# Normed rows of the output stage on ScalarE, their offset on GpSimd

### What is the reference?

```python
mu = O.mean(axis=-1, keepdims=True)
var = O.var(axis=-1, keepdims=True)
Y = (O - mu) / jnp.sqrt(var + GN_EPS) * gn_gamma + gn_beta
W = jax.nn.relu(x @ wg_w)
return W * Y @ wo_w          # added to x by the caller
```

### Which lines change?

ACT writes `yn` as row * rstd + offset, with offset = -mean * rstd. POOL makes the offset with two more small operations per group, and its loop over groups is unrolled. ACT writes the rows of group 0 ahead of the split of the weights, and those of group g + 1 between the first and the second scaled tile of group g. DVE keeps the statistics, and waits for the rows of the group before ahead of the new mean and variance.

```diff
@@ gpsimd
+            def factors(g):
+
+                norm.on_pool(pool, g)
+                pool.tensor_scalar(minus_mean[:, :], norm.meanvar[:, :, 0], -1.0, None, ALU.mult).then_inc(mean_turned, 1)
+                pool.wait_ge(norm.rstd_ready, g + 1)
+                pool.wait_ge(mean_turned, g + 1)
+                pool.tensor_tensor(offset[:, :], minus_mean[:, :], norm.rstd[:, :], ALU.mult).then_inc(offset_ready, 1)
+
             norm.pool_start(pool)
-            norm.on_pool(pool, 0)
+            factors(0)
             split.on_pool(pool, range(len(split.parts)))
-            norm.on_pool(pool, 1)
-            with pool.Fori(2, NG) as g:
-                norm.on_pool(pool, g)
+            for g in range(1, NG):
+                factors(g)
@@ scalar
-            split.on_scalar(act, range(len(split.parts)))
-            act.wait_ge(small_loaded, 16)
-
...
+            def rows(g):
+                act.wait_ge(offset_ready, g + 1)
+                wait_count(act, turned, g * KD)
+                for i in range(GT):
+                    act.activation(yn[:, i, :].rearrange("p (h d) -> p h d", h=KD), out_row(g, i), ACT.Identity,
+                                   scale=norm.rstd[:, i:i + 1], bias=offset[:, i:i + 1]).then_inc(norm.normed, 1)
+
             def gated(g, slot):
                 scaled(g, 0)
+                if g + 1 < NG:
+                    rows(g + 1)
                 for c in range(1, KD):
                     scaled(g, c)
                     hi_part(g, slot, c - 1)
                 hi_part(g, slot, KD - 1)
 
+            rows(0)
+            split.on_scalar(act, range(len(split.parts)))
+            act.wait_ge(small_loaded, 16)
@@ vector
             def norms(g, meanwhile=None):
                 for i in range(GT):
                     norm.stats_on_vector(dve, g, i, out_row(g, i))
+
+                wait_count(dve, norm.normed, g * GT)
                 norm.meanvar_on_vector(dve, g, meanwhile)
-                wait_count(dve, turned, g * KD)
-                for i in range(GT):
-                    norm.rows_on_vector(dve, i, out_row(g, i), yn[:, i, :].rearrange("p (h d) -> p h d", h=KD))
```

More of the change, by code:

```diff
@@ L1493, in output_stage @@
         norm = Norm(mem, "out_norm", GN_EPS, kept.passed)
+        minus_mean, offset = sb("out_minus_mean", [P, GT]), sb("out_offset", [P, GT])
+        mean_turned, offset_ready = sem("out_minus_mean_ready"), sem("out_offset_ready")
         shared, router = kept.shared_split, kept.router_norm
```

### Where does the old version spend its time?

The page is one execution under the profiler, slowest core; times in us unless marked ns, Lnnn a source line. Parts: engine busy times, 40 slices in busy tenths (PEclk is TensorE's granted clock), DMA queues, the critical chain, the costliest instruction groups (busy, mean ns, idle before and its releaser), DMA issues. The chain is left out here.

```text
span 1052.8 us, 15007 instructions
## 1 busy us (share of the span) xinstructions
PE 915.0 (87%) x4445; PEld 722.2 (69%) x4447; DVE 707.4 (67%) x1225; ACT 493.8 (47%) x890; POOL 357.5 (34%) x323
## 2 busy tenths in 40 slices
PE   1258768889999999996899798598899999999998
PEld 1246647668787787884777677487767777777676
DVE  5968898756777767777552677588866455455466
ACT  5446633468888888885333465345422011011111
POOL 1130100057778787775000000314201222222174
PEclk9959889999999999998899899799899999999999
DMA  7210100042222121211000210302223677764387
GB/s 230 81 40 4 67 1 0 3 143 111 83 82 110 55 110 58 107 56 50 21 1 1 81 40 0 122 1 80 81 81 129 205 228 242 248 214 135 97 258 219
DMA packets 36728, 101.91 MB, mean 97 GB/s; under 512 B 5120, under 2 KB 5632, under 8 KB 34112
## 3 DMA queue, kind: packets, MB, share of 16 engines
q1 hardware_dynamic: 22880, 67.69, 18.5%
q0 software_dynamic: 6320, 20.71, 6.8%
q10 hardware_dynamic: 7488, 13.01, 3.3%
HBM read 80.56 MB, written 20.84 MB: 96 GB/s over the span
## 5 line engine op out<-in xcount | busy, mean ns | idle before, releaser
L840 POOL TENSOR_TENSOR expert_hid<-expert_prod,expert_gates 128x512 f32<-128x512 f32 x128 | 205.9, 1614 | 64.9 <-DVE expert_w_lo L894 32.5
L907 DVE TENSOR_TENSOR expert_prod<-up,expert_relu 128x512 f32<-128x512 f32 x128 | 88.4, 691 | 80.4 <-ACT expert_relu L870 72.4
L1821 POOL DMA_INDIRECT route_rows<-xn_scratch,slot_token x47 | 44.7, 951 | 185.8 <-PE turn L2210 135.9
L898 DVE TENSOR_TENSOR expert_hidp_lo<-expert_hid,expert_hidp_hi 128x512 fp32r<-128x512 f32 x128 | 101.6, 794 | 0.1
L1873 ACT ACTIVATE route_rows<-up 128x256 f32<-128x256 f32 x47 | 18.0, 384 | 169.2 <-PE up L2223 169.2
L865 ACT ACTIVATE expert_relu<-gate 128x512 f32<-128x512 f32 x128 | 76.2, 595 | 32.0 <-PE gate L61 30.6
L858 ACT ACTIVATE expert_hidp_hi<-expert_hid 128x512 fp32r<-128x512 f32 x128 | 80.5, 629 | 21.2 <-POOL expert_hid L840 18.2
L2233 PE MATMUL row<-w_ring,route_rows 128*128 x188 | 88.3, 593 | 0.0
L870 ACT ACTIVATE expert_relu<-expert_relu 128x512 f32<-128x512 f32 x128 | 79.5, 621 | 0.1
L2059 DVE COPY route_rows<-row 128x512 f32<-128x512 f32 x47 | 32.5, 692 | 42.1 <-PE row L2233 42.1
L59 PE MATMUL out<-xnt_hi,w_front_hi 128*128 128x512 f32 x96 | 42.4, 442 | 16.0 <-issue 14.5
(11 more groups left out here) (384 smaller groups left out, 2385.4 us busy)
## 6 DMA issues: line engine op xcount, KB each, us to landing
expert_gates<-gate_scratch SPq DMA_DIRECT2D x16, 1024.0 KB, 5.5
y_scratch<-route_rows ACTq DMA_DIRECT2D x47, 256.0 KB
w_ring<-in_wrt_up SPq DMA_DIRECT2D x16, 512.0 KB, 3.9
w_ring<-in_wrt_down SPq DMA_DIRECT2D x16, 512.0 KB, 5.6
expert_raw<-in_experts SPq DMA_DIRECT2D x16, 384.0 KB, 3.2
x_rows<-in_x SPq DMA_DIRECT2D x4, 1024.0 KB, 5.3
ctx_t<-in_ctx_t SPq DMA_DIRECT2D x4, 1024.0 KB, 5.0
ctx_raw<-in_ctx_t SPq DMA_DIRECT2D x4, 1024.0 KB, 4.8
```

The costliest lines, as they stand in the source:

```text
L840: pool.tensor_tensor(hid[:, m % 4], prod[:, m % 2], gates[:, i, g * GW:(g + 1) * GW], ALU.mult).then_inc(hid_ready, 1)
L898: dve.tensor_tensor(hidp[1][:, m % 4], hid[:, m % 4], whole(hidp[0][:, m % 4]), ALU.subtract).then_inc(hid_lo, 1)
L907: dve.tensor_tensor(prod[:, m % 2], up_bank[m % 2][:, :], relu2[:, m % 2], ALU.mult).then_inc(prod_ready, 1)
```

### How long did it take before?

| | |
|---|---|
| median of 3 runs | 1052.8 us (1052.72 to 1053.55) |
| the profiled execution | 1054.51 us, span 1052.8 us |
| busy over the span | PE 87%, DVE 67%, ACT 47%, POOL 34% |
| output stage in the trace | about 666.7 to 735 us |
| first rows of group 0 (DVE, `yn`) | start at 671.10 us |
| `yn` on DVE, whole stage | 16 rows, 9.3 us |
| granted clock, 668 to 680 / 680 to 690 / 690 to 730 | 0.53 / 0.71 / 1.00 |
| DVE busy, 680 to 690 / 690 to 700 / 700 to 710 | 8.99 / 9.16 / 8.55 us of 10 |
| PE busy, same stretches | 9.96 / 9.81 / 10.00 us |

### Faster or slower?

Change in run time: +0.92%.

The change made the kernel slower: 1062.2 us median of 4 runs (1060.88 to 1065.21) against 1052.8 us before, a ratio of 1.0092 with a 95% interval of 1.0078 to 1.0106, so 8.2 to 11.2 us.

A forecast was written before the change was run, and what follows sets the result against it. The output stage was taken as bound by a serial chain through DVE, on which the rows stay. Head +5.3, groups 1 and 2 +2.4 and +1.7, last group nothing: +9.4 us, so 1062.5 us, range 1058 to 1066.

The forecast's parts named there:

- The head: Output stage's start: ScalarE's rows(0) delay POOL's splits and group 1's factors, +2.9; with the group's +2.4, +5.3 us.
- The group step: Serial chain per group: 4.3 us gained against 1.9 lost, so +2.4 us, and +1.7 for the third group.
- The last group hides its gating: End of the output stage: the last group has no norm and hides its gating under PE's rows.
- The clock: Output stage: PE's gaps grow to some 3 us; lower granted clock may put 0 to 3 us on top.
- The sum: Whole output stage: +5.3 at the head, +2.4 and +1.7 for groups 1 and 2, together +9.4 us.
- The way to the other side: Output stage: DVE limits by volume, half its 9.3 us of rows comes back, 1048 us; chance of faster 0.04.
- The forecast's opening: Output stage: PE waits for no arithmetic of its own but for DVE; idle 1.35 us ends after DVE's adds begin.

The follow-up runs named there:

- factors first: The changed kernel, but GpSimd makes rstd and offset of group 1 ahead of its four splits of the weights; 1057.6 us, ratio 1.006.
- the second scaled tile first: The changed kernel, but ScalarE makes each group's second scaled tile ahead of the next group's normed rows; 1060.5 us, ratio 1.0084.
- doubled turns: The changed kernel, but TensorE does the 16 transposes of the last group twice; 1062.1 us, ratio 1.0075.
- halved rows: The changed kernel, but ScalarE writes two of each group's four normed rows and DVE the other two; 1058.1 us, ratio 1.004.

### Why was the prediction right?

The forecast was 1062.5 us (1058 to 1066); the kernel took 1062.2 us, against 1052.8 before. Main cause: the output stage is paced by a serial chain that crosses the engines once per group (DVE's statistics, GpSimd's factors, normed rows, ScalarE's scaled tile, DVE's gates and low parts, DVE's adds, TensorE's next products). The normed rows stayed on that chain when they moved, and on ScalarE they, the offset they need and the scaled tile queued behind them take longer than on DVE. Counted from its first statistics, the stage's last add ended at 79.5 us instead of 68.2.

- **The head, forecast +5.3 us.** Right: TensorE's first output product came 5.27 us later. GpSimd's splits of the weights ended 3.04 us later (forecast 2.9), since ScalarE wrote four rows before it split, and group 1's factors stand behind those splits. The other 2.2 us are the terms of the group step below, which are paid in group 0's gating too (forecast 2.4). With only groups 0 and 1 on ScalarE the same 5.27 us appeared and no group step was added; with group 1's factors made ahead of the splits 4.2 of them went away and the kernel took 1057.6 us.
- **The group step, forecast +2.4 and +1.7 us.** Right: from first product to first product it grew from 13.92 to 16.10 us and from 14.27 to 16.01 us, so +2.2 and +1.7; from DVE's end of group 0's gating to its first adds, and from there to the adds of the next group, it is +2.4 and +1.7. With only groups 2 and 3 on ScalarE these steps were 16.35 and 16.01 us. The terms are in the trace: from rstd's end to offset's end 0.58 us (forecast 0.6), four rows 2.94 us, scaled tile 0.75 us until the gate could start, and 4.79 us from there to the adds (forecast near 4.7). Two of the four rows given back to DVE took 1.1 and 1.4 us off the steps and gave 1058.1 us; the scaled tile put ahead of the rows took about 0.6 us off each.
- **The last group hides its gating, forecast 0.** Right as to the gating: TensorE ran from group 2's first product to the end without a wait for it.
- **The clock, forecast 0 to 3 us on top, none of it in the sum.** The term was there in the stage: 24.90 us from group 2's first product to the last add instead of 22.77. 1.5 us of these 2.1 go with a stretch at the lower granted level (1.2 GHz, 721 to 724 us) right behind a gap of 2.58 us; with 16 repeated transposes in that gap the clock stayed at 2.4 GHz and this part of the stage took 23.36 us, as it did, within 0.01 us, in the two others that had no low stretch there (only groups 0 and 1 on ScalarE; two rows of each group there). The other 0.6 us are a slower pace of matmuls at full clock, told of below, which was not foreseen.
- **The sum.** Forecast 9.4 us; the times give 9.5 (8.2 to 11.2), the stage in the profiled executions 11.3 = 5.27 + 2.18 + 1.74 + 2.13. That the timed difference hit the centre is partly luck: the stage itself lost about 2 us more than the sum. In its profiled execution the new kernel was also 1.7 us quicker ahead of the stage and 2.2 us quicker behind it, where no code was changed. Most of that looks like chance: of six more kernels that differ from the new one in this stage alone, three took as long outside the stage as it did (980.4 to 980.8 us against 980.7), three nearly as long as the kernel before (984.0 to 984.3 against 984.6). About 1.0 us behind the stage is not: in all seven kernels with new code the router's logits were copied 13.95 to 13.97 us after the last add, against 14.95 in the kernel before.
- **The way to the other side, 1048 us by a DVE limited by its volume.** It fell: DVE's busy time in the stretch from 690 to 700 us dropped from 9.16 to 4.39 us, and what it gained was idle time, 5.50 us ahead of one gate product in each of two groups. A busy DVE had been a busy link of the chain, and nothing else was waiting for it. Nor was there much to win behind the head: before the change TensorE, which does the products, stood idle for only 0.18 and 1.35 us ahead of those of groups 1 and 2. The forecast's opening, that TensorE waits for DVE and not for its own work, was too plain there: ahead of group 1's products the two nearly tied. The longer chain showed as more idle time of TensorE, 1.75 us instead of 0.18 and 2.58 instead of 1.35, which is 1.6 of the 2.2 us and 1.2 of the 1.7 by which the steps grew; in the rest of them TensorE was at its own work, which went more slowly.

ScalarE's price for a row could be had from a row of the same kind in the profile before (four in 2.94 us, the router's rows), and came out the same. The Trainium skill, page "ScalarE: Activation LUTs", section "Rules for kernel authors", budgets some 0.3 us for each activation with a per-partition bias and 0.83 ns for each element; for 512 elements that makes, as an estimate, 0.72 us. The trace agrees as to the pace, (2.94 - 0.80) / 3 = 0.71 us from one row to the next; the 0.80 is what a single row took from its own start to its end. The same section advises VectorE for adds and multiplies. The traces agree: on DVE four of these rows took 1.92 to 2.87 us in the kernel before, on ScalarE 2.93 to 2.94.

### What carries over to other kernels?

An engine at 9 tenths in a stretch may be the pace by its volume or by its place in a chain; moving one of its steps to an idler engine helps only if the step leaves the chain or gets shorter there. Price such a move as the sum along the chain (new inputs that the step needs, its duration on the new engine, what stands behind it in that engine's order), per group. And look at the stage's head by itself: here the head cost 5.3 us and the two groups behind it 3.9, and moving one small computation ahead of GpSimd's four splits gave 4.6 us back (4.1 of them seen in the stage's trace).

### What did the runs show of the hardware that was not expected?

- With the new code the output products ran at a slower pace with the clock granted at 1.00: three 128x512 matmuls take 0.70 us from start to start of the next three, against 0.68 before (median of one, 396 against 389 ns). That is some 0.6 us over the last two groups' 32 such triples. It was the same in the kernels with groups 0 and 1 on ScalarE, groups 2 and 3 on ScalarE, factors first, the second scaled tile first, doubled turns and halved rows (0.70 us in each), also where no ScalarE row ran beside them. The products' own code is the same in all, and other stages kept their pace (390 ns for a matmul of the expert products between 300 and 400 us, before and after). What the seven kernels share against the one before is GpSimd's unrolled loop and two small tiles (16 bytes a partition each) that are allotted ahead of `yn`, `z` and the products' operands. Whether either plays a part was not tried; the cause stays open.
- Gaps of like length on TensorE were not followed by the same clock. Ahead of group 2's products, gaps of 2.23 to 2.58 us (four kernels) each had a stretch at 1.2 GHz behind them and gaps of 1.06 to 1.43 us none; ahead of group 1's products no gap had one, up to 2.58 us. What sets the two places apart was not tried. All the stretches are read from one execution of each kernel.
